# State-space stage: dt matmuls of two sequences on two row parts, a later gate product, one logarithm per channel pair

### What does this kernel compute?

```python
xs, z = split(x @ W_in)              # 2 x 256 channels
xs = silu(depthwise_conv3(xs))
xp = xs @ W_xproj                    # 64 dt columns, 16 B, 16 C
dt = softplus(xp_dt @ W_dt + b_dt)   # K = 64, 256 channels
decay = exp(-dt.mean(-1))            # one number per token
S = scan(h * decay + B * xs.mean(-1)).sum(-1)
y = tile(C * S, 16)                  # to 256 channels
y = layernorm(y) * ln_g + ln_b
out = (y * silu(z)) @ W_out
```

### What was edited?

- Loop: VectorE takes the first convolution, the normalization and the second convolution of a sequence before the product of C and silu(z) of the sequence two behind, and TensorE takes the gate matmuls three sequences behind (they were two behind).
- dt matmuls: the projections of odd sequences are laid with the dt rows on partitions 64 to 127 and the C, B and mean rows from partition 0 on; the dt weights are held twice, on partitions 0 to 63 and 64 to 127. `dt_pe(k)` issues the matmuls of two sequences in turn, one on each half of the rows.
- Softplus: VectorE forms (1 + e0)(1 + e1) for the two channel chunks, and ScalarE takes one logarithm of 512 columns instead of two (one instruction of 1024). `g_dve` is one operation instead of two.
- Tail order: output matmuls 0 to 2 go between the dt matmuls, through one accumulator bank, with their additions on VectorE between the absolute sums; the squares move from VectorE to GpSimd.

The core of the diff (the layout of tiles and the building of weights are left out):

```diff
+                cols, rows = (slice(DTR, WW), P) if b % 2 else (slice(0, NW), NW)
...
+            def a_bank(b):
+                return 6 if b > B - 3 else 5 + b % 2
...
             def a_pe(b):
 
                 nc.tensor.wait_ge(s["dve_step"], DVE_AT["w_gate"])
                 nc.tensor.wait_ge(s["chz"], b + 1)
-                need(nc.tensor, s["a_sb"], b - 1)
+                need(nc.tensor, s["a_sb"], b if b > B - 3 else b - 1)
                 for i in range(TILES):
                     for c in range(DC):
-                        last = nc.tensor.matmul(bank[5 + b % 2][:, i * P:(i + 1) * P], chz[b % 2][:, c, i * P:(i + 1) * P], w_g[:, c, :],
+                        last = nc.tensor.matmul(bank[a_bank(b)][:, i * P:(i + 1) * P], chz[b % 2][:, c, i * P:(i + 1) * P], w_g[:, c, :],
                                                 start=(c == 0), stop=(c == DC - 1))
                 last.then_inc(s["a_ps"], 1)
...
-            def dt_pe(b):
-                if b >= 3:
-                    nc.tensor.wait_ge(s["abs_act"], DC * (b - 2))
-                elif b == 0:
+            def dt_pe(k):
+
+                if k == 0:
                     nc.tensor.wait_ge(s["xs_sb"], DC * B)
-                elif b == 1:
                     nc.tensor.wait_ge(s["z_act"], DC * B)
+                    nc.tensor.wait_ge(s["wide_sb"], 2)
+                elif k == 1:
+                    nc.tensor.wait_ge(s["wide_sb"], B)
+                    nc.tensor.wait_ge(s["a_sb"], B - 3)
+                    nc.tensor.wait_ge(s["abs_act"], DC)
                 else:
-                    nc.tensor.wait_ge(s["wide_sb"], B)
-                    nc.tensor.wait_ge(s["a_sb"], B - 1)
-                need(nc.tensor, s["wide_sb"], b + 1)
+                    nc.tensor.wait_ge(s["abs_act"], DC * (2 * k - 1))
                 for c in range(DC):
-                    last = nc.tensor.matmul(bank[2 * (b % 3) + c][:], w_dt[:, c * P:(c + 1) * P], wide[0:DTR, b, :], start=True, stop=True)
-                last.then_inc(s["dt_ps"], 1)
+                    for f in range(2):
+                        b, rows = 2 * k + f, slice(f * DTR, (f + 1) * DTR)
+                        done = nc.tensor.matmul(bank[2 * (b % 3) + c][:], w_dt[rows, c * P:(c + 1) * P], wide[rows, b, :], start=True, stop=True)
+                        if c == DC - 1:
+                            done.then_inc(s["dt_ps"], 1)
...
             def v_pe():
 
-                nc.tensor.wait_ge(s["dve_step"], DVE_AT["squares"])
+                nc.tensor.wait_ge(s["tables"], 5)
                 nc.tensor.wait_ge(s["a_sb"], B)
-                nc.tensor.wait_ge(xnT_ready, f0 + B)
+                nc.tensor.wait_ge(s["x_gate"], 3)
                 nc.tensor.matmul(bank[7][0:B, :], ident[0:B, 0:B], u8, start=True, stop=False)
...
-            D_BANK = (4, 5, 0, 1, 2, 3, 6, 4)
+            D_BANK = (7, 7, 7, 4, 5, 0, 1, 2)
 
             def d_pe(b):
 
-                if b < 6:
-                    nc.tensor.wait_ge(s["abs_act"], DC * (6 + b // 2))
-                elif b == 6:
-                    nc.tensor.wait_ge(s["dve_step"], DVE_AT["v_tok"])
+                if b == 0:
+                    nc.tensor.wait_ge(xnT_ready, f0 + B)
+                elif b < 3:
+                    nc.tensor.wait_ge(s["x_gate"], b)
                 else:
-                    nc.tensor.wait_ge(s["x_gate"], 1)
+                    nc.tensor.wait_ge(s["abs_act"], DC * (6 + (b - 3) // 2))
...
             def exp_act(b):
-                nc.scalar.wait_ge(s["abs_sum"], b + 1)
+                nc.scalar.wait_ge(s["abs_sum"], E_AT[("abs", b)])
                 nc.scalar.activation(e_all[:, b, :, :], e_all[:, b, :, :], ACT.Exp, scale=-1.0).then_inc(s["e_sb"], 1)
 
             def ln_act(b):
-                nc.scalar.wait_ge(s["e_sb"], b + 1)
-                nc.scalar.activation(e_all[:, b, :, :], e_all[:, b, :, :], ACT.Ln, bias=1.0).then_inc(s["ln"], 1)
+                nc.scalar.wait_ge(s["abs_sum"], E_AT[("prod", b)])
+                nc.scalar.activation(e_all[:, b, 0, :], e_all[:, b, 0, :], ACT.Ln).then_inc(s["ln"], 1)
...
+            def prod_dve(v, b):
+
+                v.wait_ge(s["e_sb"], b + 1)
+                slot["chain"](nc.vector.tensor_scalar(e_all[:, b, 1, :], e_all[:, b, 1, :], 1.0, None, ALU.add))
+                nc.vector.scalar_tensor_tensor(out=e_all[:, b, 0, :], in0=e_all[:, b, 0, :], scalar=1.0, in1=e_all[:, b, 1, :],
+                                               op0=ALU.add, op1=ALU.mult).then_inc(s["abs_sum"], 1)
+
             def g_dve(v, b):
 
                 v.wait_ge(s["ln"], b + 1)
-                slot["chain"](nc.vector.scalar_tensor_tensor(out=abs_sum[:, b, :], in0=abs_sum[:, b, :], scalar=0.5, in1=e_all[:, b, 0, :],
-                                                             op0=ALU.mult, op1=ALU.add))
-                nc.vector.tensor_tensor(abs_sum[:, b, :], abs_sum[:, b, :], e_all[:, b, 1, :], ALU.add).then_inc(s["g"], 1)
-
-            def squares_dve(v):
-
-                v.wait_ge(s["rows"], 16 * (B + 3))
-                nc.vector.tensor_tensor(in8, in8, mean8, ALU.mult)
-                nc.vector.tensor_tensor(c_all, c_all, c_all, ALU.mult).then_inc(s["dve_step"], 1)
+                nc.vector.scalar_tensor_tensor(out=abs_sum[:, b, :], in0=abs_sum[:, b, :], scalar=0.5, in1=e_all[:, b, 0, :],
+                                               op0=ALU.mult, op1=ALU.add).then_inc(s["g"], 1)
+
+            def squares_pool(g):
+
+                g.wait_ge(s["rows"], 16 * (B + 6))
+                nc.gpsimd.tensor_tensor(in8, in8, mean8, ALU.mult).then_inc(s["tables"], 1)
+                nc.gpsimd.tensor_tensor(c_all, c_all, c_all, ALU.mult).then_inc(s["tables"], 1)
...
                     if b > 0:
                         wide_pe(b - 1)
-                    if b > 1:
-                        a_pe(b - 2)
                     if b + 1 < B:
                         norm_pe(f0 + b + 1)
+                    if b > 2 and b + 1 < B:
+                        a_pe(b - 3)
                 dt_pe(0)
+                a_pe(B - 4)
+                wide_pe(B - 1)
+                a_pe(B - 3)
                 dt_pe(1)
-                wide_pe(B - 1)
+                d_pe(0)
                 a_pe(B - 2)
-                for b in range(2, 5):
-                    dt_pe(b)
+                dt_pe(2)
+                d_pe(1)
                 a_pe(B - 1)
-                for b in range(5, B):
-                    dt_pe(b)
+                dt_pe(3)
+                d_pe(2)
                 v_pe()
-                d_pe(0)
-                d_pe(1)
+                d_pe(3)
+                d_pe(4)
                 for b in range(B):
                     mean_pe(b)
-                    if b == 2:
-                        d_pe(2)
-                d_pe(3)
                 state_pe()
-                for b in range(4, B):
+                for b in range(5, B):
                     d_pe(b)
...
                     pad_act(b)
                     if b + 1 < B:
                         xn_act(b + 1)
+                    if b > 3:
+                        a_act(b - 4)
                     z_act(b)
                     if b > 0:
                         wide_act(b - 1)
-                    if b > 1:
-                        a_act(b - 2)
                     if b + 1 < B:
                         norm_act(f0 + b + 1, (b + 1) % 2)
+                xs_act(B - 1)
                 abs_act(0)
-                xs_act(B - 1)
                 abs_act(1)
+                a_act(B - 4)
                 wide_act(B - 1)
                 exp_act(0)
-                a_act(B - 2)
+                a_act(B - 3)
                 for b in range(1, B):
                     if b + 1 < B:
                         abs_act(b + 1)
                     exp_act(b)
-                    if b == 3:
+                    if b == 2:
+                        a_act(B - 2)
+                    if b == 4:
                         a_act(B - 1)
                 for b in range(B):
                     ln_act(b)
...
                 w_bar_dve(v)
                 for b in range(B):
+                    conv_dve(v, b, 0)
+                    if b == 0:
+                        w_wide_dve(v)
+                    if b + 2 < B:
+                        norm_a(v, f0 + b + 2, b + 2)
+                    conv_dve(v, b, 1)
+                    if b == 1:
+                        w_gate_dve(v)
                     if b > 1:
                         chz_dve(v, b - 2)
-                    for c in range(DC):
-                        conv_dve(v, b, c)
-                    if b == 0:
-                        w_wide_dve(v)
+                for b in range(B + 2):
+                    if b > 1:
+                        prod_dve(v, b - 2)
+                    if b < B:
+                        abs_dve(v, b)
                     if b == 1:
-                        w_gate_dve(v)
-                    if b + 2 < B:
-                        norm_a(v, f0 + b + 2, b + 2)
```

(79 more changed lines are left out.)

### What does the profiler show before the change?

One profiled execution on the slowest core, in us unless ns is written; L12 is line 12 of the kernel. 1 busy time (PEld: TensorE's weight loads), 2 busy tenths in 40 slices (PEclk: granted clock), 3 DMA queues, 4 the chain that ended last, 5 costly groups with the idle time before them and its releaser, 6 DMA issues.

```text
span 1421.7 us, 22503 instructions
## 1 busy us (share of the span) xinstructions
PE 1248.2 (88%) x7168; PEld 786.8 (55%) x7168; DVE 1119.6 (79%) x2379; ACT 880.3 (62%) x1535; POOL 507.4 (36%) x760
## 2 busy tenths in 40 slices
PE   6768999588899889998789999899998889889998
PEld 5557999212223223222468999666665445656665
DVE  6866879889999889899568989788876564778785
ACT  5856777268888768887778778334343667233442
POOL 6771446642553433511552346334411210210100
PEclk9988999689999999999999999899999997999999
DMA  7495665522222212210535655545541110154434
GB/s 263 137 352 179 215 208 186 177 72 67 89 68 67 78 46 72 95 35 2 187 133 186 215 200 194 139 101 110 116 91 30 28 32 10 40 119 83 105 77 119
DMA packets 116528, 167.88 MB, mean 118 GB/s; under 512 B 18868, under 2 KB 63380, under 8 KB 115388
## 3 DMA queue, kind: packets, MB, share of 16 engines
q1 hardware_dynamic: 109244, 151.76, 36.1%
q0 software_dynamic: 7168, 14.69, 3.5%
HBM read 80.66 MB, written 45.09 MB: 88 GB/s over the span
## 4 chain that ended last, share of the span: by engine, by line
PE 47%; DVE 27%; issue 8%; ACT 7%; DMA 6%; POOL 3%; SPq 2%; DVEq 0%; ACTq 0%; POOLq 0%
DVE shared L2297 6%; PE bank L1678 6%; PE bank L2375 5%; DMA shared<-p_coef_rows 4%; PE pair L950 3%; PE pair L952 3%; PE pair L951 3%; PE pair L2357 3%; DVE shared L1034 3%; PE pair L1590 3%; PE pair L1592 3%; PE pair L1591 3%; PE pair L2289 3%; ACT shared L2365 2%; DVE shared L1032 2%
## 5 line engine op out<-in xcount | busy, mean ns | idle before, releaser
L2297 DVE TENSOR_REDUCE shared<-pair 128x2 f32<-128x1024 f32 x256 | 310.0, 1218 | 38.6 <-PE pair L2289 35.7
L2365 ACT ACTIVATE shared<-pair 128x1024 f32<-128x1024 f32 x256 | 260.5, 1021 | 50.5 <-PE pair L2357 48.7
L950 PE MATMUL pair<-shared 128*128 128x256 f32 (+1 forms) x704 | 227.3, 323 | 8.7 <-issue 3.6
L952 PE MATMUL pair<-shared 128*128 128x256 f32 (+1 forms) x704 | 217.7, 309 | 0.0
L951 PE MATMUL pair<-shared 128*128 128x256 f32 (+1 forms) x704 | 217.3, 309 | 0.0
L1034 DVE TENSOR_TENSOR shared<-shared 128x512 fp32r<-128x512 f32 x208 | 155.4, 756 | 59.7 <-ACT shared L1024 56.6
L1645 ACT ACTIVATE shared<-pair 128x512 f32<-128x512 f32 x144 | 85.5, 595 | 179.9 <-PE pair L1592 178.1
L1590 PE MATMUL pair<-shared 128*128 128x512 f32 x288 | 154.0, 535 | 5.1 <-DVE shared L1600 5.1
L1018 ACT ACTIVATE shared<-pair,shared 128x256 f32<-128x256 f32 x288 | 121.3, 476 | 48.8 <-PE pair L952 42.4
L950 PEld LDWEIGHTS pair<-shared 128*128 128x128 f32 x704 | 137.0, 195 | 16.7 <-issue 4.3
L2375 PE MATMUL bank<-shared 128*9 128x512 f32 x1024 | 137.6, 610 | 4.5 <-ACT shared L2365 4.3
(11 more groups left out here) (382 smaller groups left out, 2266.5 us busy)
## 6 DMA issues: line engine op xcount, KB each, us to landing
shared<-shared SPq DMA_DIRECT2D x144, 256.0 KB, 2.4
shared<-p_coef_rows SPq DMA_DIRECT2D x64, 512.0 KB, 8.6
shared<-xs_rows SPq DMA_DIRECT2D x36, 256.0 KB, 3.0
ys_rows<-shared SPq DMA_DIRECT2D x36, 256.0 KB, 2.5
w_keep<-shared SPq DMA_DIRECT2D x8, 1024.0 KB, 12.6
shared<-w_keep SPq DMA_DIRECT2D x16, 512.0 KB, 8.7
shared<-p_q_parts SPq DMA_DIRECT2D x64, 96.0 KB, 2.3
shared<-p_k_parts SPq DMA_DIRECT2D x64, 96.0 KB, 2.4
```

What stands on the lines that cost most here:

```text
L950: nc.tensor.matmul(out_bank, w_hi, x_hi, start=start, stop=False)
L952: return nc.tensor.matmul(out_bank, w_lo, x_hi, start=False, stop=stop)
L2297: nc.vector.tensor_reduce(mneg[:, i, 2 * c:2 * c + 2], pair_of("max", b, m)[:], AX_X, ALU.max, negate=True).then_inc(s["mx_read"], 1)
L2365: nc.scalar.activation(probs[st % 2][:, 2 * p:2 * p + 2, :], pair_of("exp", b, 2 * st + p)[:], ACT.Exp, scale=scale).then_inc(s["exp_done" ...
```

### How fast was the old version?

| what | before |
|---|---|
| time, median of 3 runs | 1413.77 us (1410.29 to 1413.96) |
| the profiled execution's own time | 1423.46 us |
| its span | 1421.7 us |
| TensorE busy | 1248.2 us, 88% |
| VectorE busy | 1119.6 us, 79% |
| ScalarE busy | 880.3 us, 62% |
| GpSimd busy | 507.4 us, 36% |

### Did it help?

New time over old: 0.9856, so faster.

The new kernel takes 1393.3 us (median of 4 runs, 1390.13 to 1398.67) against 1412.03 us for the kernel before (1407.85 to 1413.96): a ratio of 0.9856, 95% interval 0.9822 to 0.989. The medians differ by 18.7 us; the ratio makes it some 20 us.

A forecast was written before the change was run, and what follows sets the result against it. The prediction bounded the loop's gain by TensorE's 13.5 us of idle time and took ScalarE as the floor of the dt stretch. Savings of 7 (loop) + 4 + 5 (tail) = 16 us gave 1397 us, range 1387 to 1408.

The forecast's parts named there:

- The loop's term: Loop: product behind both convolutions and gate matmuls a third sequence behind save 7 us of TensorE's 13.5 us idle.
- The reason given for the loop: Loop: VectorE's queue has the C product ahead of the convolution; one waited 6.51 us for its transfer, blocking everything behind.
- Side by side on the two row parts: Tail, dt matmuls: two sequences on separate row parts halve sixteen matmuls' time; saves 4 us of ScalarE's 9.5 us idle.
- One logarithm and one sum: Tail behind the last exponential: one sum and half the logarithm left, mean products set pace; 14.9 to 9.5 us, 5 saved.
- two tail terms: Tail: 4 us from dt matmuls on separate row parts, and 5 us behind the last exponential.
- The way to slower: Tail: matmuls between dt pairs wait for gates, clock halves, row parts don't overlap; about 1420 us, slower given 0.06.

### Why was the prediction right, and where its terms were off?

**The main cause is the new order of the loop.** With the loop alone put back to its old order the kernel took 1407.5 us, against 1393.3 us for the new kernel: 14.2 us. Each set against the kernel before as it ran beside it (1414.9 and 1412.0 us), the old loop with the new tail saves 7.4 us and the new kernel 18.7 us, so the loop's order is worth 11 to 14 us of a gain of 19 to 20. In the traces the stage up to the scan takes 121.7 us before, 109.4 us with the old loop and the new tail, and 95.8 us in the new kernel. VectorE's waits for the transfer of the repeated C rows fell from 21.1 to 1.9 us, and TensorE's idle time in the loop from 13.5 to 4.1 us.

**The total came out near the forecast partly by luck.** 1397 us was predicted, with a range of 1387 to 1408 and 16 us saved as 7 (loop) + 4 + 5 (tail); it was 1393.3 us. The mechanisms were in the main the ones forecast, but the loop gave more than its 7 us and the new tail by itself 7.4 us in the medians instead of 9, so two misses in part cancel.

**The loop's term was half of what it is.** The prediction saw that a product waiting for its transfer held VectorE's queue, set the 13.5 us that TensorE idles in the loop as the bound, and took 7 us of it because ScalarE's copies and the normalization follow one another. That discount was the step that failed. In the new kernel a step costs 7.38 us, the sum of TensorE's five pieces (1.72 + 1.72 + 1.72 + 0.44 + 1.79). ScalarE, busy 43.1 of 53.6 us, is on the chain only ahead of two early steps, with about 1.1 us of copies each. Some 12.6 us were gained in the loop in this pair of traces: 9.4 us of TensorE's 13.5 us of idle time, and 3.2 us because the same matmuls kept it busy for less, the input matmuls of a step 1.72 us instead of 1.98 where no gap stands ahead of them, at a granted clock of 0.97 instead of 0.95.

**The reason given for the loop was incomplete.** The late product was held in two queues: on VectorE ahead of the convolutions, on TensorE through the gate matmuls ahead of the transposes. With the product alone put back ahead of the convolutions the stage up to the scan takes 9.4 us more (the kernel 1404.6 us). With the gate matmuls alone put back to two sequences behind and ahead of the transposes, it takes 31 us more (1424.0 us, slower than before the change), because the product now comes last in VectorE's step and the next sequence's transposes queue behind it. The one move makes the product late without harm to the convolutions; the other makes its lateness harmless to TensorE. Against the old loop with the new tail (109.4 us up to the scan), VectorE's new order alone gives 126.9 us, and the later gates, with the statistics between the convolutions, 105.2 us; together they give 95.8 us. Not tried by themselves were the place of the statistics between the convolutions, and the gates' lag of a third sequence apart from their new place behind the transposes.

**Side by side on the two row parts: right, and worth a little more than was taken.** Eight records of dt matmuls (four matmuls) at full clock fell from 3.70 to 1.99 us. With matmuls that read all rows, which start one after another 0.86 us apart, the first part of the tail, up to the last exponential, took 5.4 us more (31.65 against 26.24 us), where the prediction had 4 us; it had ScalarE's work as the floor, and TensorE's work set it. Up to the scan 3.8 us remained, as the output products behind it ran at a higher clock there. The kernel's median was 4.2 us higher, but the kernel before was 2.8 us slower beside that run too, so the medians by themselves don't show this term. The Trainium skill, page "TensorE: Matmul & The Clock Gate", section "The mechanism", states that row groups of the array can work on different matmuls at the same time; these traces agree, with 1.99 against 3.70 us.

**One logarithm and one sum: right in kind, somewhat too much taken.** The prediction had the mean products pacing the end at 0.95 us a sequence, with 9.5 us where 14.9 us had been, 5 us saved (the 14.9 us ended with the last sum, 1.1 us before the last mean product). From the last exponential to the scan the new kernel takes 12.5 us, where it was 16.8: 4.3 us saved. With one logarithm of 1024 columns and two sums per sequence put back, the tail grew by 3.0 us (the kernel's median by 5.6 us, or 2.5 us against the kernel before beside each), and each mean product waited for its second sum. So the mean products (7.03 us for eight) pace the end, and the products on VectorE fall into idle time, as forecast. What the 9.5 us left out is that output products 3 and 4 still stand ahead of the mean products in TensorE's queue: they hold it for 4.7 us behind the last exponential, at a fallen clock, where table load, one logarithm and one sum take 2.5 us (1.28 + 0.53 + 0.69).

**What the two tail terms don't cover.** Row parts and softplus give back 6.8 us of tail in the traces. Between the kernel before and the one with only the new tail lie 12.2 us in the traces, but 7.4 us in the medians (1414.87 and 1407.48 us, measured together). The profiled execution of the kernel before took 1423.5 us, 11 us above its median, and its tail had a stretch at half clock (below) that cost it some 5 us: six dt matmuls in 8.98 us instead of 5.41, and a gate product in 3.44 instead of 1.95. What the new places of the output matmuls are worth by themselves was not tried and stays open.

**The way to slower** (matmuls between the dt pairs that make TensorE idle and its clock halve) did not occur in the first part of the tail: its 26.2 us show 25.3 us of TensorE work at a granted clock of 0.98. The loop shows how near it lies: with the gate matmuls alone put back its granted clock was 0.89 and the kernel took 1424.0 us.

### What carries over to other kernels?

Where a result comes late from a transfer, look for every in-order queue that meets it, and move its consumers back in all of them at once; here one such move alone made the kernel slower. When the chain can be broken, bound the gain by the idle time of the engine with the most work in that stretch (13.5 us here, and 12.6 us were gained), and ask by rows what would keep it from being reached before discounting it. Two matmuls that each read at most half of the rows can be issued in turn on the two halves; here four such matmuls took 1.92 us, where four that read all rows took 3.45 us, and the product behind them took 0.2 us more. When a run is compared with a kernel timed on another occasion, set each against the baseline that ran beside it: here the baseline alone moved by 2.8 us.

### What did the runs show of the hardware that was not expected?

**TensorE's clock fell while it was busy.** The kernel before, two windows of its tail (start and end, length, busy us of TensorE, its weight loads, VectorE, ScalarE and GpSimd, granted clock, DMA share, GB/s):

```profile
1176.00:1187.00 11.00, 11.00 (x25) 5.65 (x24) 3.21 (x4) 6.63 (x9) 0.00 (x0) 0.53 0.10 18
1177.00:1183.00 6.00, 6.00 (x8) 2.30 (x7) 2.52 (x3) 4.42 (x6) 0.00 (x0) 0.50 0.15 25
```

A granted clock of 0.50 is the lower of the two levels, 1.2 GHz, and TensorE was busy all 6 us of that window; it had idled 1.28 us just before the dt matmuls. In the new kernel the clock was 0.76 from 1175 to 1182 us, behind a wait of 0.88 us and matmuls with eight columns of weights or of output. With the all-rows dt matmuls the same sequence, with the same wait, ran at 1.00. The 32 output matmul records behind that sequence can be compared in all seven kernels: they took 3.82 us with the all-rows dt matmuls and 5.37 to 6.62 us in the six others, whose dt matmuls read 64 rows each. That is one execution of each kernel, and what made the clock fall stays open.

**VectorE's operations waited for GpSimd's.** The new kernel's timeline where GpSimd forms the squares, VectorE's rows first and then GpSimd's:

```profile
1168.60 1.05 DVE L2971 TENSOR_SCALAR shared<-shared 128x512 f32<-128x512 f32 x1
1169.68 1.41 DVE L2972 SCALAR_TENSOR_TENSOR shared<-shared 128x512 f32<-128x512 f32 x1
```

```profile
1168.10 1.26 POOL L2984 TENSOR_TENSOR staged<-staged 8x512 f32<-8x512 f32 x1 [28.63 <-DMA staged<-shared]
1169.33 1.21 POOL L2985 TENSOR_TENSOR shared<-shared 128x512 f32<-128x512 f32 x1
```

Elsewhere in the same trace these two VectorE operations take 0.42 and 0.69 us. The 1.35 us cost nothing here, as the exponential that needs the next sum came only at 1172.84, when ScalarE had finished the absolute values ahead of it. The Trainium skill, page "SBUF — State Buffer", section "SBUF: two separate sides", says that the two engines share a pair of ports that one of them holds for a whole instruction; these traces agree. In the new kernel and four of the other runs a VectorE operation that reads no accumulator bank began while such a GpSimd operation had 0.7 us or more still to run, nine cases in all. Each time the VectorE operation ended 0.29 us (TENSOR_SCALAR) or 0.55 to 0.56 us (two tensor inputs) behind the end of GpSimd's. That is its usual time less 0.13 to 0.14 us, so it seems to do its work only when GpSimd is done.
